# Expert stages of a vision tower: ScalarE copies the first fp16 part of the gated product from VectorE's fp32 product

## The diff under test

VectorE makes the product once, in fp32, ahead of the finishing operation of the tile before instead of behind it. ScalarE copies the fp32 product into the first fp16 part, behind its silu and its copy of transposed parts, and signals `hid_high`. VectorE's subtraction waits for that signal.

```diff
+        hid_high = sem("hid_high")
...
+            def hid_first(n, u):
+                act.wait_ge(hid_parts, n * UNITS + u + 1)
+                act.activation(hsplit[:, u, 0, :], hid[:, u, :], ACT.Copy).then_inc(hid_high, 1)
+
             def tile(n, b, first=False, more=True):
                 for u in range(UNITS):
                     silu(n, u)
...
                         hid_copy(n, 0)
                     elif not first:
                         hid_copy(n - 1, u + 1)
+                    hid_first(n, u)
...
                 dve.tensor_scalar(sup[:, u, :], bank[u][:, UNIT:2 * UNIT], LIMIT * SCALE, -LIMIT * SCALE, ALU.min,
                                   ALU.max).then_inc(up_out, 1)
+                dve.wait_ge(up_out, n * UNITS + u + 4)
+                dve.wait_ge(hidT_ps, n * UNITS + u - 2) if not isinstance(n, int) or n >= 1 else None
+                dve.scalar_tensor_tensor(out=hid[:, u, :], in0=sgate[:, u, :], scalar=SILU_LIMIT, in1=sup[:, u, :],
+                                         op0=ALU.min, op1=ALU.mult).then_inc(hid_parts, 1)
                 if between is not None:
                     between()
-                dve.wait_ge(up_out, n * UNITS + u + 4)
-                dve.wait_ge(hidT_ps, n * UNITS + u - 2) if not isinstance(n, int) or n >= 1 else None
-                for dst in (hsplit[:, u, 0, :], hid[:, u, :]):
-                    dve.scalar_tensor_tensor(out=dst, in0=sgate[:, u, :], scalar=SILU_LIMIT, in1=sup[:, u, :],
-                                             op0=ALU.min, op1=ALU.mult).then_inc(hid_parts, 1)
-                dve.wait_ge(hid_parts, (n * UNITS + u) * 2 + 2)
+                dve.wait_ge(hid_high, n * UNITS + u + 1)
                 dve.tensor_tensor(hsplit[:, u, 1, :], hid[:, u, :], hsplit[:, u, 0, :],
                                   ALU.subtract).then_inc(hid_out, 1)
```

## The program it belongs to

```python
def _expert(xf, W1, W2, W3):
    gate = jnp.minimum(xf @ W1, LIMIT)            # D=192 -> I=768
    up = jnp.clip(xf @ W3, -LIMIT, LIMIT)
    return jax.nn.silu(gate) * up @ W2            # I=768 -> D=192
...
y = _expert(flat, w1s, w2s, w3s)                  # shared expert
h = jax.nn.silu(gate_h) * up_h                    # routed experts, E=8
out_e = jnp.einsum('eti,eid->etd', h, w2)
routed = jnp.einsum('etd,te->td', out_e, combine) # two of eight per token
return (y + routed).reshape(B, T, D)
```

## Baseline

| what | value |
|---|---|
| time, median of 3 runs | 933.55 us (931.33 to 935.26) |
| profiled execution: time, span | 938.66 us, 936.9 us |
| PE busy | 797.0 us (85%) |
| DVE busy | 682.9 us (73%) |
| ACT busy | 443.7 us (47%) |
| from 580 to 620 us (shared expert), PE, DVE, ACT busy | 40.00, 36.19, 21.42 us |
| from 740 to 780 us (routed experts), PE, DVE, ACT busy | 38.73, 33.47, 20.16 us |

### Its profile

One profiled execution on the slowest core, in us unless ns is written; L12 is line 12 of the kernel. 1 busy time (PEld: TensorE's weight loads), 2 busy tenths in 40 slices (PEclk: granted clock), 3 DMA queues, 4 the chain that ended last, 5 costly groups with the idle time before them and its releaser, 6 DMA issues.

```text
span 936.9 us, 19981 instructions
## 1 busy us (share of the span) xinstructions
PE 797.0 (85%) x5702; PEld 486.7 (52%) x5703; DVE 682.9 (73%) x1473; ACT 443.7 (47%) x818; POOL 416.9 (44%) x468
## 2 busy tenths in 40 slices
PE   5999968679899787686887559999799999999994
PEld 5864423345577511111766536666566666666663
DVE  4677687833477587696576788989688888888884
ACT  1333356443233566777434425555355455455452
POOL 7589889940022788887002027600232223333332
PEclk9999987579999978798897579999999999999998
DMA  9634344410100144444505931230322222222211
GB/s 288 223 118 146 116 132 143 130 54 1 59 2 2 58 131 134 129 136 123 228 1 198 405 118 67 70 57 22 124 33 30 34 34 34 34 34 34 34 24 14
DMA packets 64830, 87.88 MB, mean 94 GB/s; under 512 B 12832, under 2 KB 51056, under 8 KB 63632
## 3 DMA queue, kind: packets, MB, share of 16 engines
q1 hardware_dynamic: 54016, 69.76, 23.1%
q0 software_dynamic: 9600, 14.93, 7.3%
q10 hardware_dynamic: 1168, 2.58, 1.0%
HBM read 53.74 MB, written 33.51 MB: 93 GB/s over the span
## 4 chain that ended last, share of the span: by engine, by line
PE 70%; DVE 15%; ACT 6%; issue 4%; DMA 2%; DVEq 0%; ACTq 0%; POOL 0%; POOLq 0%
PE psum L1165 21%; PE psum L1184 10%; PE psum L913 9%; PE psum L1174 4%; PE psum L496 3%; PE psum L507 2%; DVE arena_b L531 2%; PE psum L1109 2%; PE psum L883 2%; PE psum L1006 2%; PE psum L483 2%; PE psum L1053 1%; PE psum L1018 1%; PE psum L1146 1%; PE psum L394 1%
## 5 line engine op out<-in xcount | busy, mean ns | idle before, releaser
L1165 PE MATMUL psum<-arena,xT 128*128 (+1 forms) x930 | 234.3, 383 | 11.5 <-issue 6.5
L868 POOL DMA_INDIRECT out<-orow,dest x44 | 79.0, 1796 | 189.4 <-DVE orow L1847 178.4
L1425 ACT ACTIVATE arena_b<-psum 128x256 f32<-128x256 f32 x186 | 71.3, 383 | 183.0 <-PE psum L1165 158.8
L1833 DVE SCALAR_TENSOR_TENSOR arena_b<-arena_b 128x256 f16<-128x256 f32 x372 | 141.1, 421 | 14.2
L1165 PEld LDWEIGHTS psum<-arena,xT 128*128 128x128 f16 x930 | 86.8, 99 | 82.5 <-issue 15.9
L1184 PE MATMUL psum<-arena,hidT 128*128 (+1 forms) x1116 | 128.0, 248 | 0.9 <-ACT hidT L1430 0.9
L1430 ACT ACTIVATE hidT<-psum 128x512 f16<-128x512 f16 x186 | 110.8, 596 | 9.9 <-PE psum L1174 9.3
L1826 DVE TENSOR_SCALAR arena_b<-psum 128x256 f32<-128x256 f32 x186 | 78.8, 424 | 30.6 <-ACT arena_b L1425 28.0
L913 PE MATMUL psum<-arena 97*128 97x384 f32 (+1 forms) x288 | 99.8, 503 | 0.3 <-DVE arena_b L1599 0.3
L795 POOL TENSOR_TENSOR hidT<-stage,scale 128x512 f16<-128x512 f32 (+1 forms) x81 | 81.8, 1010 | 37.7 <-DMA stage<-in_w 32.8
L1184 PEld LDWEIGHTS psum<-arena,hidT 128*128 128x128 f16 x1116 | 90.6, 98 | 6.2 <-issue 1.3
(11 more groups left out here) (226 smaller groups left out, 1174.2 us busy)
## 6 DMA issues: line engine op xcount, KB each, us to landing
stage<-in_w SPq DMA_DIRECT2D x54, 256.0 KB, 2.9
arena<-parts SPq DMA_DIRECT2D x8, 1536.0 KB, 12.9
arena<-in_patches SPq DMA_DIRECT2D x18, 384.0 KB, 7.8
parts<-hidT SPq DMA_DIRECT2D x54, 128.0 KB, 2.4
parts<-stage SPq DMA_DIRECT2D x54, 128.0 KB, 2.5
stage<-in_w SPq DMA_DIRECT2D x27, 192.0 KB, 2.4
arena<-parts SPq DMA_DIRECT2D x8, 576.0 KB, 33.2
xrow<-slots SPq DMA_DIRECT2D x44, 96.0 KB, 1.9
```

Of the source, the lines that this page charges most:

```text
L868: pool.indirect_dma_start(out[:, :], bass.IndirectOffsetOnAxis(dest[:, m, 0:1], 0), orow[:, m % 2, :], None, compute_op=ALU.add).then_inc( ...
L1165: mm = pe.matmul(bank[u][:, :], xT16[:, b, k, :], w13_all[:, ds(e * 2 * W13 + w * W13 + h * 2 * HIDDEN + u * 512, 512)], start=(k, h, w) = ...
L1833: dve.scalar_tensor_tensor(out=dst, in0=sgate[:, u, :], scalar=SILU_LIMIT, in1=sup[:, u, :], op0=ALU.min, op1=ALU.mult).then_inc(hid_parts, 1)
```

## Measured

Run time went up by 0.91%.

The changed kernel took 941.99 us (median of 4 runs, 937.83 to 944.41) against 932.85 us (4 runs, 931.33 to 935.26) of the kernel before: ratio 1.0091, 95% interval 1.0048 to 1.0133. The part ahead of the expert stages varies by itself, so that a single execution says little: in the profiles of six kernels that are alike there, the first gate-and-up product started anywhere from 535.2 to 545.9 us. The changed kernel's profile is the one at 535.2, and so its span (936.1 us) is no longer than the one before (936.9 us). What follows therefore compares stretches of the expert stages.

What follows compares the result with a forecast made beforehand. The prediction took TensorE to set the pace of the expert stages at 1.79 us a unit, with VectorE's loop about 1.79 us after the change. With TensorE's work unchanged it forecast no change: 933.0 us, range 928.0 to 940.0.

Steps and rivals of the forecast that it cites:

- TensorE sets the pace and its work stays: Expert stages: TensorE's transposes, down and gate-and-up products run back to back, 1.79 us a unit, unchanged by the change.
- VectorE's loop hardly shortens, about 1.79 us: Expert stages, one unit: VectorE's 1.76 us becomes about 1.79 us through clip, product, ScalarE's copy, hand-offs and subtraction.
- The finishing operation fits into the wait for the copy: Third unit of a tile: VectorE's finishing operation fits into its wait for ScalarE's copy, estimated at 0.38 us.
- The subtraction's slack: VectorE's subtraction feeds a transpose that TensorE issues a unit later, so there is slack.
- The waits of 0.5 us look like TensorE's own loop boundary: Gate-and-up product's 9 waits for VectorE's clip, 4.5 us in total, look like TensorE's loop boundary; faster needs VectorE behind some.
- The strongest slower way: ScalarE round trip, in order on both engines, costs 0.05 us over 1.79 in 186 units: 9 us, 943 us; slower 0.20.

## Afterwards

### Why the prediction was wrong

The prediction was no change, 933.0 us with a range of 928 to 940. The changed kernel took 941.99 us against 932.85 (ratio 1.0091, 1.0048 to 1.0133).

**The main cause.** The change put VectorE's finishing operation (the one that reads the finished down product out of its PSUM bank) behind the product of the third unit. It now starts 1.19 us behind the start of that down product's last part in place of 0.96, some 0.2 us later against TensorE, and TensorE's next down product, which writes that bank, waits for its signal. In the kernel before, 0.59 us lay between the end of the finishing operation and that down product; in the changed one 0.36 us. With this move alone, and none of the rest of the change, four routed tiles (one turn of their loop, called a period) took 24.64 us; the kernel before took 24.08 and the changed one 24.79. With the finishing operation put back and the rest of the change kept they took 24.11. So the move made 0.56 of 0.71 us, and taking it back removed 0.68. The loop's body runs 10 times, and the expert stages became 7.4 us longer.

**How 0.2 us becomes 0.7 us a period.** The changed kernel's TensorE timeline right behind the second unit's gate-and-up product of a routed tile, and one unit later (PEld is the load of weights):

```profile
770.01 0.24 PEld L1175 LDWEIGHTS psum<-ident,arena_b 128*128 128x128 f16 x4 [0.46 <-issue]
...
770.04 0.38 PE L1175 MATMUL psum<-ident,arena_b 128*128 128x128 f16 x4
...
771.77 0.42 PEld L1175 LDWEIGHTS psum<-ident,arena_b 128*128 128x128 f16 x4
...
771.99 0.39 PE L1175 MATMUL psum<-ident,arena_b 128*128 128x128 f16 x4
```

In program order TensorE loads the next expert's number into a register between that product and these transposes. One unit later, where there is no such load, the weights go in 0.22 us ahead of the transposes (771.77 against 771.99), under the matmul in flight. At 770.01 they go in 0.03 us ahead, after an idle time of 0.46 us. The Trainium skill, "TensorE: Matmul & The Clock Gate", section "Architectural detail: the array is 16× 32×32, not 1× 128×128", says that TensorE's queue can pull weight loads ahead of matmuls in flight; the 0.22 us agrees with it. In the kernel before, the weights came late at this place too, but less so:

```profile
775.00 0.27 PEld L1174 LDWEIGHTS psum<-ident,arena_b 128*128 128x128 f16 x4 [0.27 <-issue]
```

The wait for the finishing operation and the register load are rows of TensorE's sequencer (PEldq), the part of it that waits and works on registers; the view of a source line shows them: count, shortest, median and longest ns, first and last start in us. The changed kernel, then the kernel before:

```profile
L1182 PEldq EVENT_SEMAPHORE  x1: 51/51/51, 767.9 to 767.9; - x1
...
L1224 PEldq TENSOR_LOAD <-tab x1: 300/300/300, 769.3 to 769.3; - x1
```

```profile
L1181 PEldq EVENT_SEMAPHORE  x1: 51/51/51, 772.9 to 772.9; - x1
...
L1223 PEldq TENSOR_LOAD <-tab x1: 307/307/307, 774.3 to 774.3; - x1
```

In both kernels the sequencer is at the wait when the finishing operation ends (767.90 and 772.90 us), and reaches the register load 1.4 us later. The weights of the transposes then go in 2.11 us behind that end in the changed kernel and 2.10 in the kernel before; with the move alone it is 2.12, with the finishing operation put back 2.15. So this stretch of TensorE's instructions starts at the end of the finishing operation in all four kernels, and when that end comes 0.2 us later, the transposes behind the load do too. In the move alone the first tile of a period lost 0.01 us, the second 0.23 and the third 0.26, and the fourth, which has no load in that place, 0.06. In the changed kernel it was 0.14, 0.25, 0.25 and 0.07. With the loads taken out, and with them the computing of weight addresses from the register (all routed tiles computed with one expert's weights), both kernels ran a tile every 5.56 us and took 924.61 and 923.54 us. How much of the 2.1 us is due to the load (0.30 us) and how much to the address computations, the runs don't part.

**The steps of the prediction.**

- "TensorE sets the pace and its work stays": right. A unit took 1.79 us before and 1.80 after, and the stretch ahead of the loop 103.83 and 103.85 us.
- "VectorE's loop hardly shortens, about 1.79 us": right, the clips of the changed kernel stand 1.80 us apart, TensorE's pace. The copy was put at 0.38 us and took 0.416. Dropping 61 us of VectorE's work gave nothing back.
- "The finishing operation fits into the wait for the copy": this step failed. It does fit, for VectorE. But the step asked only how long VectorE was busy, not who waits for the result, and put the delay of that result at nothing. The move alone made a period of four tiles 0.56 us longer. The rows that would have told, TensorE's wait for the finishing operation and the register load behind it, were not read. The subtraction's slack was checked against its reader, and the finishing operation's wasn't.
- "The waits of 0.5 us look like TensorE's own loop boundary": half right. They are TensorE's own and stand at the loop's start, 9 times 0.5 us in both kernels, but they were gone without the register loads and their addresses, although the loop stayed. The sum left out that further loads inside the loop are hidden only as far as TensorE's sequencer is ahead of them.
- The strongest slower way was a round trip 0.05 us too long on each of 186 units, 9 us. The size is close to the 9.1 us measured, by accident: with the round trip kept and only the finishing operation put back, the period was 24.11 us.

**What stays open.** 0.15 us of a period came with the whole change and not with the move alone, about 1.6 us in all; nearly all of it stands at the first tile behind the loop's start (0.14 us behind the kernel before, against 0.01 with the move alone). There the register load behind the second gate-and-up product itself took longer; the changed kernel, then the kernel before:

```profile
L1224 PEldq TENSOR_LOAD <-tab x1: 509/509/509, 763.1 to 763.1; - x1
```

```profile
L1223 PEldq TENSOR_LOAD <-tab x1: 370/370/370, 768.4 to 768.4; - x1
```

With the move alone this load took 0.34 us, with the finishing operation put back 0.31. So neither the move alone nor the round trip alone makes it; why it took 0.51 us with both isn't shown. The list of waits has its mark: the transposes behind it (L1175) stood idle 9 times, 0.3 us each, and the list names VectorE's subtraction. By the program's count that is the wrong one: these transposes read the tile before, whose subtraction had ended at 761.21 us, 2.9 us ahead of them.

### What to carry to other kernels

When an operation is moved within one engine's order, look at what waits for its result, and how long before that reader its end lies, before asking whether it fits into a gap of its own engine; here a side operation that ended 0.2 us later made the routed tiles 5.7 us longer by itself. Slack that looks unused may be what hides something else: the finishing operation's early end gave TensorE the lead that hid part of its register loads. The place that loses can lie well behind the wait: here no idle time stood at the wait, and 0.2 us more stood at the load 1.4 us later. And where the part ahead of a stage varies from run to run, compare the period of the stage's loop in the traces: 24.08, 24.11, 24.64 and 24.79 us ordered the kernels clearly, while the spans of the first two profiles, 936.9 and 936.1 us, had the wrong sign.

### What was not expected of the hardware

- A wait of TensorE's can cost without any idle time at the matmuls behind it. The first matmul behind the wait for the finishing operation stood right behind the transposes ahead of it (768.26 us, 0.22 us behind their start, as in the kernel before), and the loss came out as idle time of the weight loads at 770.01 us.
- A load of a register took 0.30 us in most places of the loop, but 0.48 to 0.57 us at one place in every turn of the changed kernel's loop after the first.
- The loads of expert numbers, with the weight addresses computed from them, cost more than the whole change: without them the kernel before took 923.54 us against 941.02, 17.5 us less, and TensorE showed no gap from 700 to 900 us.
- ScalarE's copy of 128x256 from SBUF, fp32 to fp16, took 0.416 us, longer than a silu of the same size from PSUM, 0.380 us.
